# Value products of an attention step in two bursts instead of one, in a fused attention and MLP kernel

## The chip, the core and the metric

The program runs on one core of one Trainium2 chip. The metric is the device time of one execution in microseconds. Every time here is of the kernel before the change: its page, its times, or an answer of its trace.

## What is computed

The input x (2 x 1024 tokens of 512) is normalised to xn. Two attentions read xn, and an MLP. The result is x + attention 0 + (xn + MLP), where attention 1 only modulates the MLP's gate.

```python
# attention 0: 32 query heads of 16, 8 key/value heads, rotary positions, two maps
aw = softmax(q1 @ k1.T * scale + causal) - lam * softmax(q2 @ k2.T * scale + causal)
attn0 = (aw @ v * (1 - LAMBDA_INIT)) @ wo.T
# attention 1: 16 heads of 32, causal; it only feeds `mod`
mod = 0.1 * tanh(attention(rmsnorm(xn)) @ A)
gate = silu(h @ W_in.T + mod * (h @ A) @ B)
out = x + attn0 + xn + (gate * (h @ W_up.T)) @ W_down.T
```

## The kernel before

It is written in Bass, with one program for each engine and semaphores between them; the order on every engine is written out by hand. After the projections comes `attention_block`, which holds the change, then the output projection, the modulation and the MLP.

`attention_block` works through 40 groups of four maps (MAPS = 4): 32 groups of attention 0 (`layers[0]`; two row tiles of 64 rows, so that two score products run side by side in the array) and 8 of attention 1 (`layers[1]`; one tile of 96 or 98 rows, no pairing). Each group has NS = 9 steps. `body(g)` on TensorE runs k = 0 to 8, and beside step k:

- it scores step k + LAG (LAG = 2) transposed: `scores_t` (L1048) and, where a block lies on the diagonal, `future_masks` (L1061). There are four rounds, one for each map, and each fills one of BANKS = 3 PSUM banks. ScalarE exponentiates a bank into `probs` (L1152), and a round may reuse a bank only after the exp of the round three before it.
- it scores two units of the next groups the other way round: `scores` (L998) and `score_masks` (L1011), one unit in rounds 1 and 2, one in rounds 3 and 4. Each fills one of SLOTS = 2 slots, and VectorE reduces it to maxima (L1190, L1193), which frees the slot. These maxima are the softmax shifts of a later group.
- it multiplies the finished probabilities of step k with the values: `pv(g, k)` (L1099) into `ps_o`, one column tile of 32 for each map. Each matmul written there is two in the profile. `SUM_ROUND = 4` puts it behind round 4, as one burst.

Three more pieces of work take a slot too, in the same order of slots. `turn_out(g, 0)` (L1027) stands at the end of step 3 and `turn_out(g - 1, 1)` between rounds 2 and 3 of step 0; VectorE frees their slot after a reciprocal and a division (L1232, L1243). `turn_rows(g + 1)` (L1019) stands at the end of step 4 and is freed by a copy (L1220).

`ps_o` is summed over steps 0 to 2 and over steps 3 to 8 (FIRST_SUM, LAST_SUM). Between these, ScalarE copies it away (`read_out`, L1157). On ScalarE's own queue that copy stands behind the four exps issued at step k = 2 (for c = 0) or k = 8 (for c = 1) and ahead of those of the next k. `pv(g, 3)` and `pv(g + 1, 0)` wait for the copy.

By their masks the rounds of a step are of these kinds in a group of attention 0, where "unmasked" is one product of 512 columns, "masked" the same with one diagonal block, and "two-part" two products with their masks: k = 0 and 2 and 8 two-part (at k = 0 with narrower parts), k = 1, 3, 5, 6 unmasked, k = 4 and 7 masked. From step 4 of group 30 to step 6 of group 31, where scores of attention 0 stand beside units of attention 1, `two_beside` is the order in place of `beside`, with the burst in the same place.

Of the kernel before, what the change touches and what calls it, by code (L numbers as in the profile page):

```python
# [192 lines left out]
def project_block(nc, ins, scr, w0, w1, wp, v0, v1, ident, xin, x_loaded):  # L193
# [507 lines left out]
MAPS = 4  # L701
RING = 4
HALF = 512
# [17 lines left out]
PAIRS = MAPS // 2  # L721
# [18 lines left out]
NS = len(STEPS)  # L740


SUMS = (
    ((0, 0, 0, 512),),
    ((1, 1, 0, 384), (1, 3, 384, 128)),
    ((2, 2, 0, 256),),
    ((3, 0, 0, 512), (2, 6, 256, 256)),
    ((4, 5, 0, 384), (4, 7, 384, 128)),
    ((5, 1, 0, 512),),
    ((6, 4, 0, 512),),  # L750
    ((7, 2, 0, 512),),
    ((8, 3, 0, 512),),
)
FIRST_SUM, LAST_SUM = (0, 3), (2, 8)
LAST_READ = tuple(max(v for v in range(NS) if any(p[0] == t for p in SUMS[v])) for t in range(NS))
PROBS = 4
LAG = 2
SUM_ROUND = 4
SLOTS = 2
BANKS = 3  # L760

# [1 line left out]
PER_STEP = UNITS_G // NS  # L763
# [20 lines left out]
def attention_block(nc, layers, ones_rows, neg_lambda, ident, masks_dram):  # L784
# [4 lines left out]
    def layer_of(g):  # L789

        return layers[1] if g >= layers[1].first else layers[0]
# [22 lines left out]
    with ExitStack() as ctx:  # L814
        def sb(name, shape, dt=F32):
            return ctx.enter_context(nc.sbuf_tensor(f"att_{name}", shape, dt))

        def sem(name):
            return ctx.enter_context(nc.semaphore(f"att_{name}"))

        def psum(name, shape):
            return ctx.enter_context(nc.psum_tensor(f"att_{name}", shape, F32))
# [6 lines left out]
        vst = sb("v_stack", [P, 2, MAPS, QB, 32])  # L829
# [4 lines left out]
        probs = sb("probs", [P, PROBS, MAPS, HALF])  # L834
# [7 lines left out]
        ps_o = psum("out", [P, HALF])  # L842
# [4 lines left out]
        v_ready = sem("v_ready")  # L847
# [9 lines left out]
        exped = sem("exped")  # L857
        summed = sem("summed")
        out_read = sem("out_read")
# [6 lines left out]
        UNITS_T = MAPS * NS  # L866
# [14 lines left out]
        def scored_step(g, k):  # L881

            g1, s = (g, k + LAG) if k + LAG < NS else (g + 1, k + LAG - NS)
            return (g1, s) if g1 < GROUPS else None
# [82 lines left out]
        def _(pe):  # L967
# [12 lines left out]
            def scores(g, n, j, part):  # L980

                nonlocal bank_s
                lay, u = layer_of(g), g % RING
                h, parts = unit_of(n)[0], BANKS_S[unit_of(n)[1]][0]
                if part >= len(parts):
                    return
                if n == 0 and j == 0 and part == 0:
                    pe.wait_ge(loaded[u], loads_through(g))
                if j == 0 and part == 0:
                    bank_s = free_slot()  # L990
                r, k0, width, to, diagonal = parts[part]
                if lay.tiles == 2:
                    at = slice(P // 2 * h, P // 2 * h + lay.top_row)
                    q, k = qst[at, u, j, r * P:(r + 1) * P], kst[at, u, 0, k0:k0 + width]
                else:
                    m = 2 * h + j
                    q, k = qst[0:lay.top_row, u, m, r * P:(r + 1) * P], kst[0:lay.top_row, u, m, k0:k0 + width]
                mm = nc.tensor.matmul(ps_s[:, bank_s + j, to:to + width], q, k, start=True, stop=diagonal is None)  # L998
                if diagonal is None and j == PAIRS - 1:
                    mm.then_inc(filled, 1)  # L1000
# [29 lines left out]
            def scores_t(g, s, e, part):  # L1030

                lay, u = layer_of(g), g % RING
                if part >= len(STEPS[s]):
                    return
                jk, q0, width, to, diagonal = STEPS[s][part]
                keys, cols = slice(jk * P, (jk + 1) * P), slice(q0, q0 + width)
                n, m = UNITS_T * g + MAPS * s + e, map_of(g, s, e)
                if s == 0 and e == 0 and part == 0:
                    pe.wait_ge(rows_set, rows_through(g))
                if lay.tiles == 2:  # L1040
                    h, j = m // 2, m % 2
                    at = slice(P // 2 * h, P // 2 * h + lay.top_row + 2)
                    k, q = kst[at, u, 0, keys], qst[at, u, j, cols]
                else:
                    k, q = kst[0:lay.top_row + 2, u, m, keys], qst[0:lay.top_row + 2, u, m, cols]
                if n >= BANKS and part == 0:
                    pe.wait_ge(exped, n - BANKS + 1)
                mm = nc.tensor.matmul(ps_t[:, n % BANKS, to:to + width], k, q, start=True, stop=diagonal is None)  # L1048
                if diagonal is None:
                    mm.then_inc(scored_t, 1)  # L1050

            def future_masks(g, s, e, part, a):

                lay = layer_of(g)
                if part >= len(STEPS[s]) or STEPS[s][part][4] is None or a >= lay.tiles:
                    return
                n, to = UNITS_T * g + MAPS * s + e, STEPS[s][part][4]
                h = map_of(g, s, e) // 2
                rows = slice(P // 2 * h, P // 2 * (h + 1))
                left, right = (ident_h[rows, a], future_h[rows, a]) if lay.tiles == 2 else (ident_b, future_b)  # L1060
                mm = nc.tensor.matmul(ps_t[:, n % BANKS, to:to + P], left, right, start=False, stop=a == lay.tiles - 1)  # L1061
                if a == lay.tiles - 1 and part == len(STEPS[s]) - 1:
                    mm.then_inc(scored_t, 1)

            def beside(step, e, unit):

                for part in range(2):
                    if step:
                        scores_t(*step, e, part)
                    if unit:  # L1070
                        scores(*unit, e % PAIRS, part)
                    for a in range(2):
                        if step:
                            future_masks(*step, e, part, a)
                        if unit:
                            score_masks(*unit, e % PAIRS, part, a)
# [9 lines left out]
                for j in range(PAIRS):  # L1086
                    beside(None, j, unit)

            def pv(g, s):

                lay = layer_of(g)
                pe.wait_ge(exped, UNITS_T * g + MAPS * (s + 1))
                if s == 0:
                    pe.wait_ge(v_ready, g + 1)
                if s in FIRST_SUM and (g or s):
                    pe.wait_ge(out_read, 2 * g + FIRST_SUM.index(s))
                for part, (t, j, lo, width) in enumerate(SUMS[s]):
                    for m in range(MAPS):
                        mm = nc.tensor.matmul(ps_o[32 * m:32 * m + 32, HALF - width:HALF],  # L1099
                                              vst[:, g % 2, m % lay.kmaps, j, :], probs[:, (NS * g + t) % PROBS, m, lo:lo + width],  # L1100
                                              start=s in FIRST_SUM and part == 0,
                                              stop=s in LAST_SUM and part == len(SUMS[s]) - 1)
                mm.then_inc(summed, 1)

            def body(g):
                for k in range(NS):
                    step = scored_step(g, k)
                    for n in range(PER_STEP):
                        unit = unit_at(g, PER_STEP * k + n)
                        if g and k == 0 and n == PER_STEP - 1:  # L1110
                            turn_out(g - 1, 1)
                        if step and unit and beside_second(*step):
                            two_beside(step, n, unit)
                            if n == PER_STEP - 1 and SUM_ROUND < MAPS:
                                pv(g, k)
                            continue
                        for j in range(PAIRS):
                            if PAIRS * n + j == SUM_ROUND:
                                pv(g, k)
                            beside(step, PAIRS * n + j, unit)  # L1120
                    if SUM_ROUND == MAPS:
                        pv(g, k)
                    if k == ROWS_STEP and g + 1 < GROUPS:
                        turn_rows(g + 1)
                    if k == OUT0_STEP:
                        turn_out(g, 0)
# [12 lines left out]
            for g in range(GROUPS):  # L1139
                body(g)  # L1140
# [3 lines left out]
        def _(act):  # L1144
            def exp(g, s):
                if NS * g + s >= PROBS:
                    g0, t = (g, s - PROBS) if s >= PROBS else (g - 1, s - PROBS + NS)
                    act.wait_ge(summed, NS * g0 + LAST_READ[t] + 1)
                for e in range(MAPS):
# [799 lines left out]
```

## Time and profile before

| | us |
|---|---|
| median of 3 runs | 2363.57 (2359.61 to 2364.66) |
| profiled execution | 2362.7, span 2360.9 |
| TensorE busy | 2170.0 (92%) |
| VectorE busy | 1497.4 (63%) |
| ScalarE busy | 1048.4 (44%) |
| attention, stretch of 459 to about 1709 | 1250 |

In the profile the engines are PE (TensorE matmuls), PEld (its weight loads), DVE (VectorE), ACT (ScalarE), POOL (GpSimd) and SP (the DMA queue's engine). In a timeline a row is: start in us, duration in us, engine, line, operation, output<-inputs, shapes, count, and in brackets the idle time of the engine just before with what ended it. Rows of one line that follow each other are merged into one with a count.

### The profile page before, as it was taken

The numbers are of one execution on the slowest core, as the hardware profiler recorded it, in microseconds if no ns is written. First come the engines' busy times: TensorE is split into PE (matmuls) and PEld (weight loads), VectorE is DVE, ScalarE is ACT, GpSimd is POOL, SyncE is SP. The second block draws the span as 40 slices with busy tenths as digits, with TensorE's granted clock in tenths as the row PEclk, the third lists the DMA queues.
The fourth block names the chain that finished last, engine by engine and source line by source line (L and its number), as shares of the span: only waits on it lengthen the run. The fifth ranks groups of instructions, "written<-read, shape, count | busy, mean of one in ns | idle before, by whom it ended". The sixth has DMA issues, their size and how long they took to land. (4 is left out here: it accounts for less than half of the span.)

```text
span 2360.9 us, 42742 instructions
## 1 busy us (share of the span) xinstructions
PE 2170.0 (92%) x16776; PEld 1449.5 (61%) x16776; DVE 1497.4 (63%) x1933; ACT 1048.4 (44%) x1900; POOL 255.2 (11%) x217
## 2 busy tenths in 40 slices
PE   3798796999999999999999999999976999999999
PEld 3677674655555555555555555555565888888887
DVE  4877874677777777777777766666235444334443
ACT  3343341266666666666666665556611111111010
POOL 1533531000000000000000000000000111111111
PEclk9898897599999999999999999999987999999999
DMA  5344436333333333332223454350082000000001
GB/s 181 143 158 163 151 152 171 42 47 47 47 47 47 47 45 47 45 44 44 44 42 45 81 112 96 84 115 9 11 341 65 27 28 20 7 27 27 27 1 71
DMA packets 96872, 173.81 MB, mean 74 GB/s; under 512 B 31706, under 2 KB 44634, under 8 KB 95722
## 3 DMA queue, kind: packets, MB, share of 16 engines
q1 hardware_dynamic: 96708, 171.50, 29.9%
q8 instruction: 118, 1.93, 0.4%
q14 instruction: 46, 0.38, 0.1%
HBM read 108.47 MB, written 61.15 MB: 72 GB/s over the span
## 5 line engine op out<-in xcount | busy, mean ns | idle before, releaser
L1152 ACT ACTIVATE att_probs<-att_scores_t 128x512 f32<-128x512 f32 x1440 | 786.2, 601 | 465.6 <-PE att_scores_t L1061 345.4
L998 PE MATMUL att_scores<-att_k_stack,att_q_stack 48*128 48x512 f32 (+5 forms) x1920 | 705.2, 420 | 44.2 <-DVE att_neg_tops L1193 19.8
L1048 PE MATMUL att_scores_t<-att_q_stack,att_k_stack 50*128 50x512 f32 (+5 forms) x1920 | 719.2, 423 | 10.3 <-ACT att_probs L1152 10.2
L1190 DVE TENSOR_REDUCE att_neg_tops<-att_scores 128x2 f32<-128x1024 f32 x480 | 564.7, 1220 | 103.8 <-PE att_scores L998 59.3
L1048 PEld LDWEIGHTS att_scores_t<-att_q_stack,att_k_stack 50*128 50x128 f32 (+1 forms) x1920 | 349.2, 188 | 254.9 <-ACT att_probs L1152 173.1
L1193 DVE TENSOR_REDUCE att_neg_tops<-att_scores 128x8 f32<-128x1024 f32 x240 | 293.9, 1224 | 195.1 <-PE att_scores L1011 189.3
L998 PEld LDWEIGHTS att_scores<-att_k_stack,att_q_stack 48*128 48x128 f32 (+1 forms) x1920 | 354.3, 192 | 101.7 <-DVE att_neg_tops L1190 41.2
L1099 PE MATMUL att_out<-att_probs,att_v_stack 128*32 128x512 f32 (+3 forms) x3840 | 385.5, 497 | 0.0
L1658 PE MATMUL ps_gate_up<-ht_all,win 128*128 128x512 f32 x1536 | 365.3, 390 | 16.0 <-DVE win L1734 16.0
L1011 PE MATMUL att_scores<-att_masks 64*128 64x128 bf16 (+1 forms) x2304 | 352.9, 226 | 0.0
L1061 PE MATMUL att_scores_t<-att_masks 64*128 64x128 bf16 (+1 forms) x2304 | 347.0, 225 | 0.0
L1658 PEld LDWEIGHTS ps_gate_up<-ht_all,win 128*128 128x128 f32 x1536 | 289.4, 188 | 76.5 <-issue 16.2
L1712 ACT ACTIVATE gate_tanh<-ps_gate_up 128x512 f32<-128x512 f32 x64 | 38.5, 601 | 471.2 <-PE ps_gate_up L1658 471.2
L1743 DVE SCALAR_TENSOR_TENSOR gate<-gate_tanh,ps_gate_up 128x512 f32<-128x512 f32 x64 | 44.0, 687 | 274.0 <-ACT gate_tanh L1712 274.0
L1061 PEld LDWEIGHTS att_scores_t<-att_masks 64*128 64x128 bf16 (+1 forms) x2304 | 138.9, 96 | 80.1 <-issue 41.3
L1676 PE MATMUL ps_down<-wdown,gate_up_parts 128*128 128x512 f32 x768 | 179.1, 389 | 0.0
L1099 PEld LDWEIGHTS att_out<-att_probs,att_v_stack 128*32 128x32 f32 x3840 | 88.3, 108 | 122.9 <-issue 63.3
L1011 PEld LDWEIGHTS att_scores<-att_masks 64*128 64x128 bf16 (+1 forms) x2304 | 143.3, 98 | 32.2 <-issue 9.4
L1676 PEld LDWEIGHTS ps_down<-wdown,gate_up_parts 128*128 128x128 f32 x768 | 144.1, 188 | 29.9
L1307 POOL COPY att_v_stack<-v 128x136 f32<-128x136 f32 (+1 forms) x40 | 15.0, 377 | 1245.9 <-PE att_out L1099 1245.8
L1785 POOL TENSOR_TENSOR gate_up_parts<-gate_up,gate_up_parts 128x512 fp32r<-128x512 f32 x64 | 82.8, 1293 | 480.1 <-DVE gate_up_parts L1751 480.1
L362 PE MATMUL pj<-x1t,w 128*128 128x512 f32 x384 | 100.3, 423 | 36.6 <-DVE ht L574 31.9
(131 smaller groups left out, 1756.8 us busy)
## 6 DMA issues: line engine op xcount, KB each, us to landing
q_parts<-q_parts SPq DMA_DIRECT2D x48, 512.0 KB, 2.7
att_q_stack<-q_parts SPq DMA_DIRECT2D x192, 128.0 KB
k_parts<-q_parts SPq DMA_DIRECT2D x24, 512.0 KB, 3.0
att_k_stack<-k_parts SPq DMA_DIRECT2D x192, 64.0 KB
att_q_stack<-q_parts SPq DMA_DIRECT2D x24, 512.0 KB
att_k_stack<-k_parts SPq DMA_DIRECT2D x24, 512.0 KB
h_parts<-ht SPq DMA_DIRECT2D x16, 512.0 KB, 3.3
ht_all<-h_parts SPq DMA_DIRECT2D x2, 4096.0 KB, 24.1
```

The source lines that it names most:

```text
L362: mm = nc.tensor.matmul(pj[:, u % 2, :], w[:, a, k, col:col + P], xt[:, c, k, :], start=(k == 0 and n == 0), stop=(k == KT - 1 and n == 2))
L998: mm = nc.tensor.matmul(ps_s[:, bank_s + j, to:to + width], q, k, start=True, stop=diagonal is None)
L1011: mm = nc.tensor.matmul(ps_s[:, bank_s + j, to:to + P], left, right, start=False, stop=a == lay.tiles - 1)
L1048: mm = nc.tensor.matmul(ps_t[:, n % BANKS, to:to + width], k, q, start=True, stop=diagonal is None)
L1061: mm = nc.tensor.matmul(ps_t[:, n % BANKS, to:to + P], left, right, start=False, stop=a == lay.tiles - 1)
L1099: mm = nc.tensor.matmul(ps_o[32 * m:32 * m + 32, HALF - width:HALF], vst[:, g % 2, m % lay.kmaps, j, :], probs[:, (NS * g + t) % PROBS, m, ...
L1152: nc.scalar.activation(probs[:, (NS * g + s) % PROBS, map_of(g, s, e)], ps_t[:, n % BANKS], ACT.Exp, scale=layer_of(g).scale).then_inc(exp ...
L1190: nc.vector.tensor_reduce(tops[:, par, maps, to], ps_s[:, bank:bank + 2], AX.X, ALU.max, negate=True).then_inc(freed, 1)
L1193: nc.vector.tensor_reduce(tops[:, par, maps, to:to + SEGMENTS], ps_s[:, bank:bank + 2].rearrange("p m (s n) -> p m s n", n=P), AX.X, ALU.m ...
L1658: mm = nc.tensor.matmul(ps_g[:, f, w], win[:, slot, a, w, k, at], ht[:, x, k, cols], start=(k == 0 and n == 0), stop=last and w == 1)
L1676: mm = nc.tensor.matmul(ps_y[:, t], gp[:, c % 2, a, f, t * P:(t + 1) * P], wdown[:, slot, x, f, :], start=(f == 0 and n == 0), stop=(f == ...
L1785: nc.gpsimd.tensor_tensor(gp[:, c % 2, LO, f], gu[:, f], f32(gp[:, c % 2, HI, f]), ALU.subtract).then_inc(gp_ready, 1)
```

## The change

`SUMS` gets two tuples for each step, and `pv(g, k, n)` is called behind round 2 (n = 0) and behind round 4 (n = 1). Steps 0 and 2 have one burst only, now behind round 2. In steps 1, 3 and 4, which had two parts in one burst, the second part becomes the second burst. In steps 5 to 8 the product of 512 columns is halved into two of 256. All waits of `pv` stand ahead of the first burst, and the signal `summed` follows the last one. The same place is taken in the stretch of `two_beside`. The place of `turn_out` and `turn_rows` in the code is as before; at step 0, `pv(g, 0)` now stands ahead of `turn_out(g - 1, 1)` where it stood behind it and behind rounds 3 and 4.

```diff
 SUMS = (
-    ((0, 0, 0, 512),),
-    ((1, 1, 0, 384), (1, 3, 384, 128)),
-    ((2, 2, 0, 256),),
-    ((3, 0, 0, 512), (2, 6, 256, 256)),
-    ((4, 5, 0, 384), (4, 7, 384, 128)),
-    ((5, 1, 0, 512),),
...
+    (((0, 0, 0, 512, 0),), ()),
+    (((1, 1, 0, 384, 128),), ((1, 3, 384, 128, 384),)),
+    (((2, 2, 0, 256, 256),), ()),
+    (((3, 0, 0, 512, 0),), ((2, 6, 256, 256, 256),)),
+    (((4, 5, 0, 384, 128),), ((4, 7, 384, 128, 384),)),
+    (((5, 1, 0, 256, 0),), ((5, 1, 256, 256, 256),)),
...
-            def pv(g, s):
+            def pv(g, s, half):
 
                 lay = layer_of(g)
-                pe.wait_ge(exped, UNITS_T * g + MAPS * (s + 1))
-                if s == 0:
-                    pe.wait_ge(v_ready, g + 1)
-                if s in FIRST_SUM and (g or s):
-                    pe.wait_ge(out_read, 2 * g + FIRST_SUM.index(s))
-                for part, (t, j, lo, width) in enumerate(SUMS[s]):
+                if half == 0:
+                    pe.wait_ge(exped, UNITS_T * g + MAPS * (s + 1))
+                    if s == 0:
+                        pe.wait_ge(v_ready, g + 1)
+                    if s in FIRST_SUM and (g or s):
+                        pe.wait_ge(out_read, 2 * g + FIRST_SUM.index(s))
+                last_half = 1 if SUMS[s][1] else 0
+                for t, j, lo, width, to in SUMS[s][half]:
                     for m in range(MAPS):
...
-                mm.then_inc(summed, 1)
+                if half == last_half:
+                    mm.then_inc(summed, 1)
...
                         if step and unit and beside_second(*step):
                             two_beside(step, n, unit)
-                            if n == PER_STEP - 1 and SUM_ROUND < MAPS:
-                                pv(g, k)
-                            continue
-                        for j in range(PAIRS):
-                            if PAIRS * n + j == SUM_ROUND:
-                                pv(g, k)
-                            beside(step, PAIRS * n + j, unit)
-                    if SUM_ROUND == MAPS:
-                        pv(g, k)
+                        else:
+                            for j in range(PAIRS):
+                                beside(step, PAIRS * n + j, unit)
+                        pv(g, k, n)
```

## Rows read from the trace of the kernel before

**Rows 1.** Busy time by stretch: us, PE, PEld, DVE, ACT, POOL, PEclk, DMA share, GB/s.
```profile
459.00:1402.00 943.00, 912.71 (x10145) 489.33 (x10143) 731.13 (x864) 637.71 (x1175) 9.64 (x31) 1.00 0.33 51
1402.00:1710.00 308.00, 300.74 (x2254) 172.73 (x2248) 179.23 (x212) 184.12 (x334) 4.84 (x8) 1.00 0.30 64
```
**Rows 2.** Instructions by line: the value products.
```profile
L1099 PE MATMUL att_out<-att_probs,att_v_stack 128*32 128x512 f32 (+3 forms) x3840 | 385.5, 497 | 0.0
```
**Rows 3.** POOL timeline; one row for each group, right behind its predecessor's last burst.
```profile
972.67 0.30 POOL L1307 COPY att_v_stack<-v 128x136 f32<-128x136 f32 x1 [29.86 <-PE att_out L1099]
1003.12 0.30 POOL L1307 COPY att_v_stack<-v 128x136 f32<-128x136 f32 x1 [30.14 <-PE att_out L1099]
...
1511.24 0.67 POOL L1307 COPY att_v_stack<-v 128x544 f32<-128x544 f32 x1 [35.48 <-PE att_out L1099]
```
**Rows 4.** PE timeline, group 17, step 1, with unmasked rounds, and its burst.
```profile
977.62 0.50 PE L1048 MATMUL att_scores_t<-att_q_stack,att_k_stack 50*128 50x512 f32 x1
...
978.19 0.40 PE L1048 MATMUL att_scores_t<-att_q_stack,att_k_stack 50*128 50x512 f32 x1
...
978.86 0.50 PE L1048 MATMUL att_scores_t<-att_q_stack,att_k_stack 50*128 50x512 f32 x1 [0.28 <-ACT att_probs L1152]
...
979.29 1.07 PE L1099 MATMUL att_out<-att_probs,att_v_stack 128*32 128x384 f32 x16
980.29 0.39 PE L1048 MATMUL att_scores_t<-att_q_stack,att_k_stack 50*128 50x256 f32 x1
```
**Rows 5.** PE timeline, group 17, step 2, two-part rounds from the third on.
```profile
981.64 0.36 PE L1048 MATMUL att_scores_t<-att_q_stack,att_k_stack 50*128 50x256 f32 x1
...
983.08 0.64 PE L1099 MATMUL att_out<-att_probs,att_v_stack 128*32 128x256 f32 x8
983.65 0.49 PE L1048 MATMUL att_scores_t<-att_q_stack,att_k_stack 50*128 50x512 f32 x1
```
**Rows 6.** PE timeline, group 17, around `turn_out` and in step 5.
```profile
986.79 0.66 PE L1027 MATMUL att_scores<-ident,att_out_t 128*128 128x128 f32 x4
...
991.41 0.49 PE L998 MATMUL att_scores<-att_k_stack,att_q_stack 48*128 48x512 f32 x1 [0.33 <-DVE att_neg_tops L1190]
...
992.52 1.06 PE L1099 MATMUL att_out<-att_probs,att_v_stack 128*32 128x512 f32 x8
```
**Rows 7.** PE timeline, group 17, step 7, masked rounds.
```profile
996.25 0.50 PE L1048 MATMUL att_scores_t<-att_q_stack,att_k_stack 50*128 50x512 f32 x1
...
996.68 0.47 PE L1048 MATMUL att_scores_t<-att_q_stack,att_k_stack 50*128 50x512 f32 x1
...
997.62 0.50 PE L1048 MATMUL att_scores_t<-att_q_stack,att_k_stack 50*128 50x512 f32 x1
...
998.18 1.06 PE L1099 MATMUL att_out<-att_probs,att_v_stack 128*32 128x512 f32 x8
999.17 0.39 PE L1048 MATMUL att_scores_t<-att_q_stack,att_k_stack 50*128 50x256 f32 x1
```
**Rows 8.** PE timeline, group 18, step 0, from its second round on.
```profile
1003.58 0.36 PE L1048 MATMUL att_scores_t<-att_q_stack,att_k_stack 50*128 50x256 f32 x1
...
1004.30 0.66 PE L1027 MATMUL att_scores<-ident,att_out_t 128*128 128x128 f32 x4
1004.88 0.38 PE L1048 MATMUL att_scores_t<-att_q_stack,att_k_stack 50*128 50x256 f32 x1
1005.72 0.38 PE L998 MATMUL att_scores<-att_k_stack,att_q_stack 48*128 48x256 f32 x1 [0.45 <-DVE att_neg_tops L1193]
```
**Rows 9.** ACT timeline, group 17: the exps of k = 2, then the copy of c = 0.
```profile
981.26 2.51 ACT L1152 ACTIVATE att_probs<-att_scores_t 128x512 f32<-128x512 f32 x4 [0.99 <-PE att_scores_t L1061]
983.78 0.59 ACT L1157 COPY att_out_t<-att_out 128x512 f32<-128x512 f32 x1
```
**Rows 10.** DVE timeline: the first reduction of group 18, step 0.
```profile
1004.44 1.23 DVE L1193 TENSOR_REDUCE att_neg_tops<-att_scores 128x8 f32<-128x1024 f32 x1 [1.11 <-PE att_scores L1011]
```
**Rows 11.** PE timeline, attention 1, group 34, step 0.
```profile
1514.30 0.38 PE L998 MATMUL att_scores<-att_k_stack,att_q_stack 96*128 96x256 f32 x1 [0.76 <-DVE att_neg_tops L1193]
```

More of the change, by code:

```diff
@@ L743 @@
 SUMS = (
-    ((0, 0, 0, 512),),
-    ((1, 1, 0, 384), (1, 3, 384, 128)),
-    ((2, 2, 0, 256),),
-    ((3, 0, 0, 512), (2, 6, 256, 256)),
-    ((4, 5, 0, 384), (4, 7, 384, 128)),
-    ((5, 1, 0, 512),),
-    ((6, 4, 0, 512),),
-    ((7, 2, 0, 512),),
-    ((8, 3, 0, 512),),
[9 rows of a table added]
 )
 FIRST_SUM, LAST_SUM = (0, 3), (2, 8)
-LAST_READ = tuple(max(v for v in range(NS) if any(p[0] == t for p in SUMS[v])) for t in range(NS))
+LAST_READ = tuple(max(v for v in range(NS) if any(p[0] == t for half in SUMS[v] for p in half)) for t in range(NS))
 PROBS = 4
 LAG = 2
-SUM_ROUND = 4
 SLOTS = 2
@@ L1087, in two_beside @@
                     beside(None, j, unit)
-            def pv(g, s):
+            def pv(g, s, half):
                 lay = layer_of(g)
-                pe.wait_ge(exped, UNITS_T * g + MAPS * (s + 1))
-                if s == 0:
-                    pe.wait_ge(v_ready, g + 1)
-                if s in FIRST_SUM and (g or s):
-                    pe.wait_ge(out_read, 2 * g + FIRST_SUM.index(s))
-                for part, (t, j, lo, width) in enumerate(SUMS[s]):
-                    for m in range(MAPS):
[L1099 to L1102, printed above, removed]
-                mm.then_inc(summed, 1)
+                if half == 0:
[6 more added lines that the diff above has]
+                for t, j, lo, width, to in SUMS[s][half]:
+                    for m in range(MAPS):
+                        mm = nc.tensor.matmul(ps_o[32 * m:32 * m + 32, to:to + width], vst[:, g % 2, m % lay.kmaps, j, :],
+                                              probs[:, (NS * g + t) % PROBS, m, lo:lo + width],
+                                              start=s in FIRST_SUM and half == 0, stop=s in LAST_SUM and half == last_half)
+                if half == last_half:
+                    mm.then_inc(summed, 1)
             def body(g):
```

3 rows, old and new, of the table SUMS are left out of this document.

## The prediction

> **What bounds the kernel now.** I read the busy time by stretch first. In attention 0 TensorE is busy for 912.7 of 943 us at a granted clock of 1.00 (the 2.4 GHz level), VectorE for 731 and ScalarE for 638 [rows 1]. So TensorE's order of work sets the time, and neither other engine is full; but a busy PE hides short waits. The spacing of starts shows them, so I went to the timeline of one group, which repeats: a group takes 30.44 us when odd (0.30 + 30.14) and 30.16 when even (0.30 + 29.86), mean 30.30, and in attention 1 36.15 (0.67 + 35.48) [rows 3]. I count 30 full groups of attention 0 and 6 of attention 1 in the pattern, two part groups at the seams, and a mixed stretch of some 48 us between them.
>
> In a group the PE starts show four kinds of loss. In an unmasked step rounds 1 and 2 take 0.57 together, and round 4 then comes 0.67 behind round 3, since it waits for the exp of round 1 (three banks) [rows 4]: about 0.44 lost, at steps 1, 3 and 6; at the masked steps 4 and 7 about 0.1. At step 0, `turn_out` takes a slot, and the unit behind it waits for a reduction, 1004.88 to 1005.72 [rows 8]: 0.84. At step 5 the same happens behind `turn_rows`, until 991.41 [rows 6]. The burst lets both other engines run dry meanwhile. Spreading it can win these waits back.
>
> **What the burst costs, and what a second one costs.** From a burst's first start to the next round's: 0.57 for 256 columns [rows 5], 0.99 for 512 [rows 7], 1.00 for 384 + 128 in one burst [rows 4]. That is 0.14 fixed plus 0.85 per 512 columns, and a second part inside a burst costs 0.01. So I take 0.36 for 128 alone and 0.78 for 384, which no row shows. A burst also makes the round behind it slow to start (unmasked 0.34, against 0.23 for the next: 0.57 for both [rows 4]) and waits for the round ahead to drain: 0.43 behind a cold round, and I take 0.32 behind a warm one, whose product lasts 0.40 in place of 0.50 [rows 4].
> - Unmasked half step: 0.34 + 0.32 + 0.57 = 1.23. Step 6 becomes 2.45, against 996.25 - 993.52 = 2.73 now (993.52 is the burst at 992.52 plus 1.00) [rows 6, 7]. The split costs 0.33 and takes away a 0.44 wait and a colder drain: -0.27. Round 4 then stands 1.56 behind round 1, and the exp of round 1 is done some 1.2 behind it, so no wait is left.
> - Masked: 0.43 + 0.54 + 0.57 = 1.54 (0.43 from the first two rounds, 0.54 a little under the 0.56 behind a cold round) [rows 7]. Step 7 becomes 3.09 against 999.17 - 996.25 = 2.92: +0.17.
> - Two-part: rounds 3 and 4 with their drain take 1.44, a cold first one 0.03 more [rows 5]. Half step 1.47 + 0.57 = 2.04. Step 8 becomes 4.07 against 1003.12 - 0.17 - 999.17 = 3.78: +0.29. It has no wait to give back.
>
> **Steps 0 and 1: the burst fills a wait.** `pv(g, 0)` moves ahead of `turn_out`, which waits for the same copy, so it adds no wait. Counted from the first round: round 2 at 0.63, burst at 1.34 (0.72 behind round 2), `turn_out` at 2.34, round 3 at 2.92 [rows 8]. The reduction of the first unit runs 1.49 to 2.71 (it starts 0.14 behind the place where a burst could follow its round, as 1004.44 against 1004.30 [rows 8, 10]), so its slot is free at 2.76. The 0.84 is covered. Step 1 begins at 4.15, and its first burst stands at 4.71 to 5.49. Its second unit needs the slot of a unit filled at 4.41, reduced by 5.63 and free at 5.68: 0.2 lost. Second burst 6.34, end 6.70; step 2's first unit waits for VectorE until 6.83 (reductions in a row every 1.14). Now the two steps take 7.79 (980.29 less the first round at 972.50). **-0.96.**
>
> **Steps 2 and 3: a new wait for the copy.** On ScalarE the copy of `ps_o` stands behind the four exps of k = 2. Now the burst of step 2 is last and the copy starts as the exps end (981.26 + 2.51 = 983.77, copy 983.78, 0.59 long [rows 9]), while the burst that needs it comes at 985.36. Changed, step 2 runs: rounds at 0 and 0.69, burst 1.46, rounds 2.03 and 2.72, step 3's rounds at 3.38 and 3.61. `pv(g, 3)` could go at 3.93. But the exp of step 2's round 4 starts 0.88 behind that round (981.26 is 0.97 behind the first, cold one [rows 4, 9]), at 3.60, and ends at 4.20; the copy ends at 4.79; PE starts 0.06 later, 4.85, or 4.72 if the copy overlaps the exp as exps overlap each other. I take 4.79: **0.85 of waiting that was not there**. Queued behind this burst are rounds 3 and 4 and their unit, `turn_out`, and all that follows. Then 1.00, rounds 0.34 + 0.32, burst 0.57: `turn_out` at 7.01, against 986.79 - 980.29 = 6.50 now [rows 4, 6]. **+0.51.**
>
> **Steps 4 and 5: slots behind the turns.** From `turn_out` = 0. The second unit of step 3 fills at -0.43, is reduced and free at 0.84; step 4's first unit wants its slot at 0.59: 0.25 lost (now it has the full burst in between, and loses none). Round 2 1.28, burst 1.82 to 2.60, round 4 3.05, burst 3.58 (128 columns, 0.36), `turn_rows` 3.94, step 5 4.17. Step 5's first unit needs the slot of step 4's second, which fills at 3.05 + 0.70 and is free at 5.02: 0.85 lost. Only 0.36 of burst now stands between, where it was 1.00. Then 0.34 + 0.32 + 0.57 + 1.23: step 6 at 7.48. Now step 6 begins at 993.52 - 986.79 = 6.73, in even groups at 6.48 (the 0.28 of the group's length; there VectorE has no lambda subtraction), mean 6.60. **+0.87.** VectorE's chain behind `turn_out` then ends ahead of this and no longer decides.
>
> **Sum.** A group of attention 0: -0.96 + 0.51 + 0.87 - 0.27 + 0.17 + 0.29 = +0.61; 30 groups +18.3, steps 0 to 3 of group 30 -0.45. In attention 1 scores don't pair, rounds are longer, and PE is busy for 300.7 of 308 us with both others under 60% [rows 1], so it has hardly a bank wait to give back: each of seven splits costs 0.28 to 0.33 at full, +2.13. Step 0 gives back 0.97 (the unit there starts at 1514.30, behind 0.76 idle [rows 11]). Worked out in the same way from the same chains, the copy costs 0.39 (longer rounds leave it more time), step 5's slot 0.63, step 4's 0.08, warm starts behind steps 0 and 2 -0.19: +2.07 a group, 12.4 for six, and about +0.6 for the seams. The mixed stretch of twelve steps I set at +2. Together **+33**: 2362.7 + 33 = 2396. The profiled execution lies 0.9 under the median, so I say **2396.5**. By the ends of each term (copy 0.79 to 0.92, slots ±0.15, splits ±0.04 each, steps 0 and 1 ±0.2) this case alone spans 2384 to 2411.
>
> **The rivals.**
> - *The three new waits do not form* (the copy and the reductions end before PE returns): attention 0 +0.61 - 0.85 - 0.25 - 0.85 = -1.34 a group, attention 1 +0.87. That is 30 x -1.34, -1.3, 6 x 0.87, +2: -34, so 2329, faster. It decides at step 3: the burst must come at least 2.1 behind step 2's round 4, where the rows allow 1.2. The exps' order on ScalarE and the two slots speak against it. 8%.
> - *About the same time*: the waits take less than half of my price, since VectorE and ScalarE start earlier than I chain them: +0.61 - 0.7 a group and +1.4 in attention 1, near 2364. 5%.
> - *Short bursts don't hide their weight loads.* 1280 loads and matmuls come on top of 3840 [rows 2]; if each cost what one costs now, 385.5 / 3840 = 0.10 us, and only the four tiles shared that, 1280 x 0.10 / 4 = +32: 2429. The eight further instructions of 384 + 128 cost 0.01 [rows 4], which speaks against it. 6%.
> - *The new waits add up with VectorE falling behind at steps 1 and 6* (it needs 2.28 of 2.45): 0.5 more a group, 2412 to 2422. 11%.
>
> The Trainium skill, TensorEngine Tiling (Array Packing), Instruction Overhead, puts about 60 cycles on each matmul. By it the 1280 added ones would cost 25 ns each, an estimate of 32 us, and the time would be near the third rival's; 0.01 us for eight of them in rows 4 says they overlap over the four column tiles. The same page's Key Properties say that a change of tiling mode drains TensorE. That speaks against this change, and rows 4 to 6 agree: the drain and cold start around a burst.
>
> **How the numbers follow.** Forecast as worked out 70%, at 2396.5. The range reaches over the fourth rival and a little below the forecast's own: 2380 to 2422. A measurement tells about 0.2% (4.7 us) from no change. Faster 0.08, same 0.05, slower 0.87.
>
> **What would show it.** PE matmul count of L1099 5120. A row of `pv(g, 3)` on PE or its load with idle time ended by the copy L1157, near 0.85, once a group. Step 0 with no DVE wait of 0.8 on L998; a longer one at step 5, to some 5.0 behind `turn_out`. Bank waits of L1048 on the exps mostly gone. POOL copies 30.9 apart, odd and even alike, and 38.2 in attention 1. Steps 6 and 8 at 2.45 and 4.07. I would be wrong most easily in the slot chain of steps 4 and 5, where three queues meet, and if a short burst's fixed cost is not 0.14.

## The result and the profile after

The changed kernel takes 2396.51 us (median of 4 runs, 2394.18 to 2397.64) against 2364.11 before: ratio 1.0139, 95% interval 1.0121 to 1.0156. It is 1.4% slower, and the forecast was 2396.5. The profiled execution has a span of 2394.8, 33.9 more than before. What changed lies in attention. GpSimd copies the values once for each group. Of these copies, 38 stand behind a burst of the group before; from the first to the last of them it is 1168.2 us before and 1203.0 after (+34.8). The rest of the span gave back 0.9.

GpSimd's timeline after the change (start, duration, idle before), which answers to [rows 3]:

```profile
982.65 0.31 POOL L1303 COPY att_v_stack<-v 128x136 f32<-128x136 f32 x1 [30.69 <-PE att_out L1100]
1013.64 0.31 POOL L1303 COPY att_v_stack<-v 128x136 f32<-128x136 f32 x1 [30.68 <-PE att_out L1100]
...
1535.62 0.67 POOL L1303 COPY att_v_stack<-v 128x544 f32<-128x544 f32 x1 [37.88 <-PE att_out L1100]
```

A group of attention 0 takes 30.99 us, odd and even alike, where it took 30.44 and 30.16; one of attention 1 takes 38.55, where it took 36.15. Busy time by stretch, against [rows 1], shows none of this: PE is as busy as it was.

```profile
459.00:1402.00 943.00, 910.40 (x10978) 476.60 (x10974) 731.65 (x854) 642.33 (x1157) 9.21 (x30) 1.00 0.31 49
```

The value products by line, against [rows 2]: 5120 pieces, no idle time before them but what the copy ends.

```profile
L1100 PE MATMUL att_out<-att_probs,att_v_stack 128*32 128x256 f32 (+3 forms) x5120 | 443.0, 418 | 24.4 <-ACT att_out_t L1153 24.4
```

The timeline of PE in group 17 shows the steps. First steps 0 and 1 (group 18 of the kernel before is in [rows 8]):

```profile
983.11 0.36 PE L1047 MATMUL att_scores_t<-att_q_stack,att_k_stack 50*128 50x256 f32 x1
...
983.83 1.06 PE L1100 MATMUL att_out<-att_probs,att_v_stack 128*32 128x512 f32 x8
984.83 0.66 PE L1026 MATMUL att_scores<-ident,att_out_t 128*128 128x128 f32 x4
985.42 0.38 PE L1047 MATMUL att_scores_t<-att_q_stack,att_k_stack 50*128 50x256 f32 x1
985.42 0.38 PE L997 MATMUL att_scores<-att_k_stack,att_q_stack 48*128 48x256 f32 x1
...
988.13 0.49 PE L1047 MATMUL att_scores_t<-att_q_stack,att_k_stack 50*128 50x512 f32 x1
988.18 0.50 PE L997 MATMUL att_scores<-att_k_stack,att_q_stack 48*128 48x512 f32 x1
...
988.84 0.42 PE L1100 MATMUL att_out<-att_probs,att_v_stack 128*32 128x128 f32 x8
989.20 0.38 PE L1047 MATMUL att_scores_t<-att_q_stack,att_k_stack 50*128 50x256 f32 x1
989.31 0.38 PE L997 MATMUL att_scores<-att_k_stack,att_q_stack 48*128 48x256 f32 x1
```

The burst stands where the engine used to wait. The unit behind `turn_out` starts with its round at 985.42, where it stood 0.84 behind it. A burst of 128 columns alone takes 0.36, as taken. Step 1's second unit starts at 988.18, 0.05 behind its round, and at 989.31 the first unit of step 2 is 0.11 late, for its slot. Then steps 2 and 3, whose old rows are 981.64 to 986.79 in [rows 5, 6]:

```profile
990.77 0.64 PE L1100 MATMUL att_out<-att_probs,att_v_stack 128*32 128x256 f32 x8
991.34 0.38 PE L1047 MATMUL att_scores_t<-att_q_stack,att_k_stack 50*128 50x256 f32 x1
...
992.68 0.71 PE L1047 MATMUL att_scores_t<-att_q_stack,att_k_stack 50*128 50x512 f32 x2
993.00 0.40 PE L997 MATMUL att_scores<-att_k_stack,att_q_stack 48*128 48x512 f32 x1
994.12 1.07 PE L1100 MATMUL att_out<-att_probs,att_v_stack 128*32 128x512 f32 x8 [0.72 <-ACT att_out_t L1153]
```

The ACT timeline of the same place, against [rows 9]:

```profile
992.24 1.26 ACT L1148 ACTIVATE att_probs<-att_scores_t 128x512 f32<-128x512 f32 x2 [0.82 <-PE att_scores_t L1060]
993.40 0.58 ACT L1153 COPY att_out_t<-att_out 128x512 f32<-128x512 f32 x1
```

Round 2 of step 3 starts at 993.00 and a burst could follow at 993.32. It follows at 994.12, 0.14 behind the end of a copy that had to stand behind the exps of step 2's last rounds. That is the new wait of 0.80, once a group of attention 0. Then step 5, against [rows 6]:

```profile
996.35 0.66 PE L1026 MATMUL att_scores<-ident,att_out_t 128*128 128x128 f32 x4
...
1000.57 0.49 PE L1047 MATMUL att_scores_t<-att_q_stack,att_k_stack 50*128 50x512 f32 x1
1001.40 0.50 PE L997 MATMUL att_scores<-att_k_stack,att_q_stack 48*128 48x512 f32 x1 [0.34 <-DVE att_neg_tops L1186]
```

The unit behind `turn_rows` waits 0.83 for VectorE, until 5.05 behind `turn_out` (5.02 was forecast); before, it ended 4.62 behind it. At step 6 the wait for a bank is gone, and it runs in two equal halves, 1003.87 to 1005.10 to 1006.33:

```profile
1003.87 0.50 PE L1047 MATMUL att_scores_t<-att_q_stack,att_k_stack 50*128 50x512 f32 x1
...
1004.21 0.39 PE L1047 MATMUL att_scores_t<-att_q_stack,att_k_stack 50*128 50x512 f32 x1
...
1004.53 0.64 PE L1100 MATMUL att_out<-att_probs,att_v_stack 128*32 128x256 f32 x8
1005.10 0.49 PE L1047 MATMUL att_scores_t<-att_q_stack,att_k_stack 50*128 50x512 f32 x1
```

### The profile page after: what moved, and what is told of

Same layout as the page of the kernel before. It is cut to its first block and busy times, and to the rows that moved or that the text cites. A ratio compares the mean times of both kernels' runs of the same rounds, so it can differ in the third digit from the quotient of the medians.

```text
span 2394.8 us, 45302 instructions
## 1 busy us (share of the span) xinstructions
PE 2202.6 (92%) x18056; PEld 1445.0 (60%) x18056; DVE 1511.3 (63%) x1933; ACT 1065.5 (44%) x1900; POOL 255.5 (11%) x217
## 5 line engine op out<-in xcount | busy, mean ns | idle before, releaser
L1148 ACT ACTIVATE att_probs<-att_scores_t 128x512 f32<-128x512 f32 x1440 | 808.1, 597 | 500.6 <-PE att_scores_t L1060 386.0
L1186 DVE TENSOR_REDUCE att_neg_tops<-att_scores 128x2 f32<-128x1024 f32 x480 | 584.2, 1224 | 141.7 <-PE att_scores L1010 70.1
L1047 PEld LDWEIGHTS att_scores_t<-att_q_stack,att_k_stack 50*128 50x128 f32 (+1 forms) x1920 | 342.3, 187 | 261.4 <-ACT att_probs L1148 178.3
L1100 PE MATMUL att_out<-att_probs,att_v_stack 128*32 128x256 f32 (+3 forms) x5120 | 443.0, 418 | 24.4 <-ACT att_out_t L1153 24.4
L1100 PEld LDWEIGHTS att_out<-att_probs,att_v_stack 128*32 128x32 f32 x5120 | 102.3, 108 | 167.9 <-issue 71.8
```

The source lines that it names most:

```text
L1100: mm = nc.tensor.matmul(ps_o[32 * m:32 * m + 32, to:to + width], vst[:, g % 2, m % lay.kmaps, j, :], probs[:, (NS * g + t) % PROBS, m, lo: ...
L1148: nc.scalar.activation(probs[:, (NS * g + s) % PROBS, map_of(g, s, e)], ps_t[:, n % BANKS], ACT.Exp, scale=layer_of(g).scale).then_inc(exp ...
L1186: nc.vector.tensor_reduce(tops[:, par, maps, to], ps_s[:, bank:bank + 2], AX.X, ALU.max, negate=True).then_inc(freed, 1)
```

## The experiments

They share one body: a letter for each step says where its products go. E is whole behind round 2, L whole behind round 4, S split as in the change, J halved but both halves in the burst behind round 4. The changed kernel is `ESESSSSSS` in both attentions, the kernel before `LLLLLLLLL`.

```diff
+PLAN = ("ESESSSSSS", "ESESSSSSS")   # attention 0, attention 1; one letter a step
+def bursts_of(second, s):
+    mode = PLAN[second][s]
+    return {"E": (WHOLE[s], ()), "L": ((), WHOLE[s]), "S": HALVES[s],
+            "J": ((), HALVES[s][0] + HALVES[s][1])}[mode]
```

Besides the median I give the stretch from the first to the last GpSimd copy ("the stretch": 1168.2 before, 1203.0 after the change). It holds 37 of the 40 groups and leaves out the start of attention, which varies on its own (last section).

**The early burst of step 0 alone.**

```diff
-PLAN = ("LLLLLLLLL", "LLLLLLLLL")
+PLAN = ("ELLLLLLLL", "ELLLLLLLL")
```

> The kernel before, with one part of the change alone: the burst of step 0 stands behind round 2, ahead of the turn of the last output; all other bursts stand whole behind round 4. My theory (waits of slots and of the copy): step 0 falls from 5.11 to 4.16 us in attention 0, since the burst fills the wait for the reduction; step 1 then pays some 0.5 of it back, since its second unit needs the slot of a unit that was filled late. Steps 0 and 1 together 7.35 against 7.79, in attention 1 8.5 against 9.02: about -17, so 2347. Theory of a uniform cost (each burst costs the same wherever it stands, and waits only move): no burst is added, so 2363 within 0.2%.

Measured: 2351.96, ratio 0.9935 (0.9910 to 0.9961). The stretch is 1151.2, 17.0 shorter, as expected. Step 0 takes 4.16, and step 1 pays: its second unit finds its slot taken.

```profile
974.63 0.66 PE L1047 MATMUL att_scores<-ident,att_out_t 128*128 128x128 f32 x4
975.21 0.38 PE L1068 MATMUL att_scores_t<-att_q_stack,att_k_stack 50*128 50x256 f32 x1
975.22 0.38 PE L1018 MATMUL att_scores<-att_k_stack,att_q_stack 48*128 48x256 f32 x1
...
977.97 0.50 PE L1018 MATMUL att_scores<-att_k_stack,att_q_stack 48*128 48x512 f32 x1 [0.17 <-DVE att_neg_tops L1220]
...
978.63 1.07 PE L1124 MATMUL att_out<-att_probs,att_v_stack 128*32 128x384 f32 x16
```

A burst costs what it costs, but where it stands decides what hides behind it. The theory of a uniform cost falls. The median is 5 above the expected one, and the start of attention accounts for it: the first copy of the stretch comes at 494.31 in place of 487.62.

**The copy ahead of the third exp.** In `exp`, `read_out(g, 0)` goes behind the second exp of step k = 2.

```diff
+                    if copied is not None and e == 1:
+                        read_out(copied, 0)
```

> The changed kernel, but ScalarE copies the first half of the output away between the second and the third exp of step k = 2, in place of behind all four. My theory: the wait of the first burst of step 3 for that copy (24.4 us of TensorE idle with the copy as its end) goes, 0.80 us a group in attention 0 and about 0.33 in attention 1: -27, so 2369, and no idle time of L1100 is ended by the copy. Uniform cost of each burst: the copy only marks time that the burst would take anyway, so 2396 within 0.2%.

Measured: 2380.08, ratio to the kernel before 1.0056 (1.0040 to 1.0072). The stretch is 1179.8, 23.2 under the changed kernel, and step 3 falls from 4.25 to 3.46 us; step 4 takes 0.08 of it back, for its slot. No idle time of the value products is ended by the copy any more; the first burst of step 3 stands 0.32 behind round 2:

```profile
989.81 0.39 PE L1068 MATMUL att_scores_t<-att_q_stack,att_k_stack 50*128 50x512 f32 x1
990.13 1.06 PE L1124 MATMUL att_out<-att_probs,att_v_stack 128*32 128x512 f32 x8
```

So the copy's wait was real and worth what it showed. The median fell by 16 and not by 27: 3.8 are terms that I had taken too high, and 8.3 a later first copy (495.10 against 486.83).

**Step 4 whole again.**

```diff
-PLAN = ("ESESSSSSS", "ESESSSSSS")
+PLAN = ("ESESLSSSS", "ESESLSSSS")
```

> The changed kernel, but the burst of step 4 whole and behind round 4, as before the change. My theory: the wait of step 5's first unit behind the turn of the rows shrinks, since a burst of 1.00 us in place of 0.36 stands between the filling of a slot and its next use. Steps 4 and 5 with the turn fall from 7.52 to 7.18 us in odd groups of attention 0 and 6.72 in even ones, and by 0.9 in attention 1: about -24, so 2372. Uniform cost: one split less in 40 groups at 0.29: -11, so 2385.

Measured: 2376.17, ratio 1.0056 (1.0034 to 1.0078), so -20.3 where -24 was expected and -11 by a uniform cost; the stretch -21.4. Odd and even groups part again, as they did before the change: step 5 takes 3.08 and 2.84 where it took 3.30 in both. So more lies in this split than its own price of 0.3: the short burst left step 5's unit waiting for its slot.

**Halved, but in one burst.**

```diff
-PLAN = ("LLLLLLLLL", "LLLLLLLLL")
+PLAN = ("LLLLLJJJJ", "LLLLLJJJJ")
```

> The kernel before with the products of steps 5 to 8 halved into two of 256 columns, but both halves in the one burst behind round 4: the 1280 added matmuls of the change without its added bursts. My theory (a second part inside a burst costs 0.005 to 0.01 us): 160 x 0.005 to 0.01 = +1 to 2, so 2365. Theory of a price for each instruction (the 33 us that the change cost, over 1280 added matmuls, is 26 ns each): +33, so 2396. The Trainium skill, TensorEngine Tiling (Array Packing), Instruction Overhead, speaks for the second, with its 60 cycles for each matmul.

Measured: 2364.94 against 2363.58, ratio 1.0004 (0.9994 to 1.0013); the stretch +0.6. The bursts of sixteen pieces take 1.00 from start to the next round, as those of eight do:

```profile
997.72 1.07 PE L1124 MATMUL att_out<-att_probs,att_v_stack 128*32 128x256 f32 x16
998.72 0.49 PE L1068 MATMUL att_scores_t<-att_q_stack,att_k_stack 50*128 50x512 f32 x1
```

1280 matmuls more cost 1.4 us, or 3.1 by the upper end of the interval: 1 to 2 ns each and not 26, although 26 ns each would have explained the whole result. The price hangs on bursts. The Trainium skill's 60 cycles for each matmul (TensorEngine Tiling (Array Packing), Instruction Overhead) are not seen here. That the four column tiles hide them in each other would fit; no run tested it.

**Steps 7 and 8 whole again.**

```diff
-PLAN = ("ESESSSSSS", "ESESSSSSS")
+PLAN = ("ESESSSSLL", "ESESSSSLL")
```

> The changed kernel, but the bursts of steps 7 and 8 whole and behind round 4, as before the change. Nothing waits in these steps, so this is the bare price of a split: the changed kernel shows 3.09 and 4.06 us where the kernel before has 2.93 and 3.78 in attention 0, and 4.03 and 5.25 against 3.71 and 4.98 in attention 1. My theory: -0.44 a group in attention 0 and -0.58 in attention 1, -18, so 2378.5. Theory of the same price for all 280 added bursts (33.9 over 280 is 0.12 each): 80 bursts less, -10, so 2387.

Measured: 2385.78, ratio 1.0099 (1.0079 to 1.0119): -10.7. Taken alone, the median would speak for the uniform price. The stretch doesn't: 1187.5, so -15.5, and step by step steps 7 and 8 are back at 2.93 and 3.78 (and 3.72 and 4.98 in attention 1), -0.44 a group as expected. The stretch shows less than the 18 since it holds 37 of the 40 groups (-17.1 by these prices), and since three of them are 0.3 to 0.8 longer than their neighbours; in two of these TensorE waits at step 7 for the DMAs that the experiment after next is about. The first copy came 6.8 later than in the changed kernel, which hides much of the gain in the median.

**Only where TensorE waits.**

```diff
-PLAN = ("LLLLLLLLL", "LLLLLLLLL")
+PLAN = ("ESLLLLSLL", "ESLLLLLLL")
```

> Bursts are moved or split only where the trace of the kernel before shows TensorE waiting and no turn follows: step 0 early, step 1 split, and step 6 split in attention 0 alone; all others whole behind round 4. My theory, from the step times of the runs so far: step 1 falls from 3.20 (with step 0 early) to 2.55 us, step 6 from 2.71 to 2.46, 0.13 comes back at step 2: attention 0 1.25 a group under the kernel before, attention 1 0.65 under it, together -43, so 2320, and up to 7 more or less with the clock at the start of attention (the first steps ran at the 1.2 GHz level for longer in two of the four runs so far). Theory that the parts are not additive, since VectorE falls behind: 2335 or more.

Measured: 2325.77, ratio 0.9837 (0.9819 to 0.9856), 1.6% faster than the kernel before; the stretch 1128.9, -39.3. The groups take 29.22 and 28.95:

```profile
991.28 0.30 POOL L1341 COPY att_v_stack<-v 128x136 f32<-128x136 f32 x1 [28.91 <-PE att_out L1124]
1020.23 0.31 POOL L1341 COPY att_v_stack<-v 128x136 f32<-128x136 f32 x1 [28.65 <-PE att_out L1124]
```

The parts add up: 1.21 a group against the 1.25 expected. Few groups were longer than these, one by 1.3; in it TensorE waits at step 7 for a DMA (0.91 of idle time). The median is 5.8 above the 2320 that I expected, inside the 7 allowed for the clock at the start.

**The turns between the rounds of steps 4 and 5.** `turn_out(g, 0)` and `turn_rows(g + 1)` move behind a whole early burst, as at step 0, on PE and in the same order on VectorE.

```diff
+PLAN = ("ESESEESLL", "ESELEELLL")
+                        if k == OUT0_STEP + 1 and n == PER_STEP - 1:
+                            turn_out(g, 0)
+                        if k == ROWS_STEP + 1 and n == PER_STEP - 1 and g + 1 < GROUPS:
+                            turn_rows(g + 1)
```

> As the run before, with what step 0 does done at steps 4 and 5 too: the burst whole behind round 2, and the turn of the output (step 4) or of the rows (step 5) right behind it, ahead of rounds 3 and 4; in attention 0 step 3 is split as well, and ScalarE copies early. My theory: the burst covers the reduction whose slot the unit behind the turn needs, so steps 3 to 5 fall from 9.75 us to about 9.0, where VectorE (six reductions and the chain of the turn, 8.9) becomes their bound: 2.0 a group under the kernel before in attention 0, 2297 in all. If the slots are not what makes TensorE wait there, moving the turns gives nothing: 2318.

Measured: 2381.56, ratio 1.0086 (1.0055 to 1.0116). A clear miss: 85 above the expected time. The stretch is 1181.5, 52.6 longer than in the run before. One half of the idea holds: steps 3 and 4 with `turn_out` between take 6.28 (2.87 + 3.41), against 6.92 in the run before, of which some 0.2 is `turn_rows` that now lies in step 5. The other half does not. These are steps 5 to 7 of group 17, an ordinary odd group:

```profile
1007.29 0.27 PE L1039 MATMUL att_scores<-ident,att_neg_top_parts 128*64 128x128 f32 x1 [0.19 <-DVE att_neg_tops L1217]
1007.49 0.50 PE L1068 MATMUL att_scores_t<-att_q_stack,att_k_stack 50*128 50x512 f32 x1
1008.33 0.50 PE L1018 MATMUL att_scores<-att_k_stack,att_q_stack 48*128 48x512 f32 x1 [0.34 <-DVE att_neg_tops L1217]
...
1012.21 0.50 PE L1068 MATMUL att_scores_t<-att_q_stack,att_k_stack 50*128 50x512 f32 x1 [0.53 <-DMA att_q_stack<-att_max_rows]
```

The unit behind `turn_rows` still waits 0.84 for VectorE, now inside step 5. Step 5 takes 3.76 where it took 2.96, and steps 3 to 5 together 10.04 in place of 9.88, not the 9.0 expected. Then step 6 takes 3.31 in place of 2.46, since step 7 starts late. The rows that `turn_rows` turns go to memory tiles by four DMAs and are needed at step 7, where the next group's scores begin. `turn_rows` stands 4.3 us ahead of the place where step 7 could start, and stood 5.6 ahead in the run before; the wait for the DMAs is 0.6. So ordinary groups take 30.22 and 29.98, 1.0 more than in the run before, and that alone is some 29 us in attention 0 and 6 in attention 1.

In 30 groups the first round of step 7 waits so, with 23.2 us of idle time ahead of its matmul in all. Four groups wait longest. The first of them is group 3, with the last burst of step 6 and the first round of step 7:

```profile
574.39 0.64 PE L1124 MATMUL att_out<-att_probs,att_v_stack 128*32 128x256 f32 x8
576.60 0.63 PE L1068 MATMUL att_scores_t<-att_q_stack,att_k_stack 50*128 50x512 f32 x1 [1.56 <-DMA att_q_stack<-att_max_rows]
```

Behind this wait TensorE's granted clock is 0.58 and 0.88 in two stretches (half and full speed mixed), while it stayed at 1.00 in the kernel before.

```profile
575.00:587.00 12.00, 10.44 (x88) 5.87 (x88) 4.79 (x5) 4.40 (x9) 0.00 (x0) 0.58 0.76 101
587.00:601.00 14.00, 14.00 (x160) 7.66 (x152) 9.29 (x10) 8.96 (x17) 0.31 (x1) 0.88 0.04 11
```

The clock falls four times inside the stretch, each time right behind one of these four waits (1.56 to 2.12 us), and behind none of the others (0.5 to 1.2 us). The four groups take 33.0 to 36.5 us, some 17 us of the loss.

**The same without step 3's split and the early copy.** `PLAN = ("ESLLEESLL", "ESLLEELLL")`, the copy where it was.

> As the run before, but steps 2 and 3 as in the kernel before (whole behind round 4, copy where it was). It tells apart what splitting step 3 with the early copy is worth when VectorE bounds steps 3 to 5. My theory: nearly nothing, since VectorE then sets the end of step 5 either way: within 5 us of the run before. If TensorE bounds these steps, it is slower by 0.26 a group, +8.

Measured: 2393.65, ratio 1.0140 (1.0123 to 1.0158), 12 above the run before; expected were 5 at most, or 8 if TensorE bounds these steps. The question it was to answer was whether VectorE bounds steps 3 to 5. It doesn't: steps 3 and 4 take 6.55 in place of 6.28, 0.27 more, which is TensorE's own difference, and ordinary groups take 30.47 and 30.22, 0.25 more, which is what was expected if TensorE bounds these steps. The late rows cost time in both kernels, here with seven groups of 32.6 to 34.9 us, so the medians say little else.

**Step 3 too.** The best version so far, with steps 2 and 3 of attention 0 and the copy as above.

```diff
-PLAN = ("ESLLLLSLL", "ESLLLLLLL")
+PLAN = ("ESESLLSLL", "ESLLLLLLL")
```

> The version with bursts moved or split only where TensorE waits (2325.8), and in attention 0 steps 2 and 3 as in the changed kernel (early, split) with the early copy. My theory: steps 2 and 3 fall by 0.24 us a group (6.95 against 7.19), but less work then stands between step 3's last unit and the one behind the turn, and VectorE's chain behind the turn sets the end of step 5, so 0.1 to 0.2 of it comes back: 0.04 to 0.14 a group, about -3, so 2323. If TensorE alone bounds steps 4 and 5, all of it stays: -7, so 2318.5.

Measured: 2322.44, ratio 0.9836 (0.9819 to 0.9854): -3.3 where -3 was expected, but the runs of either kernel lie further apart than that (2318.81 to 2328.65 here, 2320.42 to 2330.61 there). The stretch, at -1.7, says more. Steps 2 and 3 gain 0.24, step 4 takes 0.32 more, since its first unit waits for its slot and a turn no longer has a full burst ahead of it, and step 5 falls by 0.1 on the mean: 0.04 a group less in all, the lower end of what was expected. By their medians the two can't be told apart.

**Step 5 too.**

```diff
-PLAN = ("ESLLLLSLL", "ESLLLLLLL")
+PLAN = ("ESLLLSSLL", "ESLLLLLLL")
```

> The same version (2325.8) with step 5 of attention 0 split too. Its first unit waits for a slot behind the turn of the rows, so TensorE has more idle time there than at step 6. My theory: that wait is VectorE's and ends where it ended; inside it a split neither costs nor brings much, 2.69 to 2.96 us for the step either way: 2326 within 3. If a split removes the wait for a bank there as at step 6, -0.25 a group and 2318; if it costs its bare 0.29 to 0.33, 2335.

Measured: 2338.80, ratio 0.9896 (0.9880 to 0.9913): +13.0, of which 9.4 in the stretch. My theory missed; the bare price came out: step 5 takes 3.03 and 3.29 in place of 2.69 and 2.96, 0.33 more. The waits in step 5 stand ahead of rounds 1 to 3, for VectorE. In these runs a split took away only a wait that stands behind it, for a bank, as at step 6.

## Why the prediction held

The forecast agrees with the median to 0.1 us. That is partly luck. The terms for the groups came out too low: 29 groups of attention 0 cost 19.4 where 17.7 was forecast, six of attention 1 14.4 where 12.4 was. All the rest (group 0, groups 30 and 31, the ends) cost 0.1 where 2.8 was, and made up for most of it. Against the steps of the prediction, in us for a group of attention 0:

| step of the prediction | forecast | measured |
|---|---|---|
| steps 0 and 1: the burst fills a wait | -0.96 | -1.08 (6.71) |
| steps 2 and 3: the copy | +0.51 | +0.66 (7.16 to the turn) |
| steps 4 and 5: slots behind the turns | +0.87 | +0.92 (7.52 from the turn) |
| step 6 | -0.27 | -0.25 (2.46) |
| step 7 | +0.17 | +0.16 (3.09) |
| step 8 | +0.29 | +0.28 (4.06) |
| group of attention 0 | +0.61 | +0.69 (30.99) |
| group of attention 1 | +2.07 | +2.40 (38.55) |

- **Steps 0 and 1.** Right in mechanism, shown by the first experiment. Two smaller misses cancel inside step 1: its first burst stands 0.14 later than taken (987.34, 4.85 behind the start of step 0, against 4.71), and its second unit loses 0.05 and not 0.2. I let step 2 begin with its late unit; it begins 0.12 earlier, and the lateness falls into the next row of the table instead. Both rows together were forecast at -0.45 and are -0.42.
- **The copy.** Right, shown by the second experiment. I took the burst at 4.79 behind step 2's start, between 4.72 and 4.85; it stands at 4.92. The copy overlapped the last exp (993.40 against 993.50), which speaks for 4.72, but the burst started 0.14 behind the copy and not 0.06, and step 2 was late by 0.11 already. The wait itself was forecast at 0.85 and is 0.80.
- **The slots.** Right to 0.05, with 0.35 lost at step 4 where 0.25 was forecast and 0.83 at step 5 where 0.85 was; the third experiment shows that step 4's split carries more than its own price. That odd and even groups become equal was forecast and is so.
- **The price of a split.** The fixed 0.14 of a burst held for 128 and 384 columns, which no row had shown: 0.36 [988.84 to 989.20 above] and 0.78. The fourth and fifth experiments show that it hangs on the burst, not on the instructions.
- **Attention 1** is the step that missed in size: +2.40 against +2.07. The largest part is step 4, +0.54 where the prediction's terms give 0.41 at most (0.33 for the split, 0.08 for the slot): its first two rounds take 0.91 in place of 0.66, since the first unit waits for its slot behind `turn_out`. The rest is spread over the other steps, with +1.01 at step 5 where its terms give 0.96 at most. Six groups make 2.0 us of it. (The first rival's +0.87 for a group of attention 1 should be +0.97 by the same terms, 2.07 less 0.39, 0.63 and 0.08; that moves its 2329 by 0.6.)
- **The seams** went the other way. Groups 30 and 31, which hold the mixed stretch, cost 1.0, and what lies outside the stretch from the first to the last copy gave back 0.9. There the clock rose 6.6 us earlier than in the kernel before (last section), which no term of the prediction had; half of that, 3.3 us, is what it may be worth, an estimate.
- **The rivals.** None came true. The gain that the first one describes is there in a kernel that avoids the new waits: with early or split bursts only where TensorE waited, it is 1.6% faster than the kernel before.

## What to carry over

A burst that lies between two streams of work has a price for each entry and leave, and it also fills the time in which other engines finish. Split it only where the issuing engine waits behind it for something that the earlier half would let ripen, and look, before moving it, at every release that counted on its length: here the copy behind the exps, and the slot behind each turn. Step times from starts in the timeline, with what each queue has ahead, gave each group's price to 0.1 us in attention 0 and to 0.33 in attention 1, where busy shares showed nothing. Follow what a moved piece feeds as well, DMAs among it: the late rows of `turn_rows` cost some 34 us (0.6 in each of 29 groups, and 17 in four of them).

## What was not expected of the hardware

The clock at the start of attention differs between kernels that do nearly the same work there. TensorE's granted clock stands at the 1.2 GHz level from about 397 us on. It rises to 2.4 GHz at 465 in the kernel before and at 458 in the changed one, but at 476 to 479 in five of the experiments. From 455 on the engine is busy without a gap in the kernels shown, and yet the clock stays low for 10 us more in one and 24 in the other. Here is 455 to 475, first the kernel before and then the one with the early burst of step 0 alone (columns as in [rows 1]):

```profile
455.00:475.00 20.00, 20.00 (x201) 11.60 (x198) 13.19 (x17) 11.82 (x22) 0.00 (x0) 0.75 0.00 1
455.00:475.00 20.00, 20.00 (x153) 11.56 (x154) 9.55 (x8) 9.59 (x18) 0.00 (x0) 0.50 0.00 1
```

The stretch of 475 to 500 us of the kernel before:

```profile
475.00:500.00 25.00, 24.13 (x277) 13.05 (x269) 18.92 (x19) 17.27 (x32) 0.30 (x1) 1.00 0.34 50
```

and that of the other:

```profile
475.00:500.00 25.00, 24.72 (x248) 12.07 (x249) 17.76 (x24) 15.06 (x30) 0.30 (x1) 0.92 0.33 50
```

The granted clock there is 1.00 in the one and 0.92 in the other, and in the 20 us ahead of it 0.75 against 0.50. The rise comes 14 us later, which at half speed is 7 us of work, and the first copy of the stretch comes 6.7 us later (494.31 against 487.62). One kernel's own runs show both: the four of this experiment are 2352.26, 2342.36, 2352.51 and 2351.67, and the one at 2342.36 has the highest mean clock (0.968 against 0.963 and 0.964). So in this kernel a difference of 5 to 8 us between medians may be the moment at which the clock rises. What decides that moment stays open.
